# Writing out the outer batch loop of a graph attention stage on three engines

**Profiler page.** The page is one execution under the profiler, slowest core; times in us unless marked ns, Lnnn a source line. Parts: engine busy times, 40 slices in busy tenths (PEclk is TensorE's granted clock), DMA queues, the critical chain, the costliest instruction groups (busy, mean ns, idle before and its releaser), DMA issues. The chain is left out here.

```text
span 3709.4 us, 56564 instructions
## 1 busy us (share of the span) xinstructions
PE 2798.4 (75%) x13194; PEld 2305.2 (62%) x13195; DVE 1849.6 (50%) x4258; ACT 964.5 (26%) x3416; POOL 1719.5 (46%) x1811
## 2 busy tenths in 40 slices
PE   1477888878784999999995456666666666738999
PEld 0366666666562888888884345444545455538998
DVE  5324445445546111111115577777777777773444
ACT  0001100000010222222222243333333333325444
POOL 0677777777760222222220376666666666300000
PEclk9888889988886999999997778888888888857999
DMA  5333333333331212222224443333333333200000
GB/s 173 92 105 111 109 116 109 110 109 110 109 97 52 70 57 84 84 84 91 77 83 132 139 109 97 97 98 97 95 100 98 97 98 97 53 17 9 20 20 21
DMA packets 152197, 327.13 MB, mean 88 GB/s; under 512 B 38743, under 2 KB 89905, under 8 KB 147938
## 3 DMA queue, kind: packets, MB, share of 16 engines
q0 software_dynamic: 85824, 236.38, 22.7%
q1 hardware_dynamic: 59762, 83.04, 6.7%
q10 hardware_dynamic: 6480, 6.42, 0.5%
HBM read 286.42 MB, written 41.40 MB: 88 GB/s over the span
## 5 line engine op out<-in xcount | busy, mean ns | idle before, releaser
L633 POOL DMA_INDIRECT G<-g_rows,srcT x784 | 743.8, 949 | 468.4 <-issue 240.6
L633 POOL DMA_INDIRECT G<-h_rows,srcT x784 | 752.1, 959 | 251.8 <-issue 237.3
L1733 PE MATMUL pS<-G,O 128*128 x2336 | 637.5, 436 | 60.0 <-DVE O L1881 59.6
L817 PE MATMUL pS<-G,O 128*128 x2336 | 568.9, 407 | 141.4 <-SPq L804 108.8
L817 PEld LDWEIGHTS pS<-G,O 128*128 128x128 f32 x2336 | 476.4, 206 | 230.4 <-issue 151.8
L1733 PEld LDWEIGHTS pS<-G,O 128*128 128x128 f32 x2336 | 491.6, 214 | 200.5 <-issue 85.0
L1361 PE MATMUL pH<-XT,w1s 128*128 128x256 f32 x1728 | 383.4, 380 | 1.2 <-SPq L1332 1.2
L1371 PE MATMUL pY<-w2s,HE 128*128 128x256 f32 x1728 | 381.9, 379 | 0.0
L1361 PEld LDWEIGHTS pH<-XT,w1s 128*128 128x128 f32 x1728 | 329.4, 191 | 46.6 <-issue 1.6
L1386 ACT ACTIVATE HE<-pH,b1s 128x256 f32<-128x256 f32 x432 | 204.4, 473 | 583.2 <-PE pH L1361 583.2
L1293 POOL DMA_INDIRECT y_rows<-YE,yidx x108 | 109.3, 1012 | 527.0 <-DVE YE L1413 510.5
(11 more groups left out here) (302 smaller groups left out, 3526.6 us busy)
## 6 DMA issues: line engine op xcount, KB each, us to landing
w1s<-in_W_dram SPq DMA_DIRECT2D x16, 1024.0 KB, 4.9
w2s<-in_W_dram SPq DMA_DIRECT2D x16, 1024.0 KB, 7.8
G<-h_rows,srcT POOLq DMA_INDIRECT x784, 2.8
Y<-y_rows SPq DMA_DIRECT2D x49, 256.0 KB, 4.5
G<-g_rows,srcT POOLq DMA_INDIRECT x784, 2.8
g_rows<-OUT SPq DMA_DIRECT2D x49, 132.0 KB, 2.8
h_rows<-ACC SPq DMA_DIRECT2D x7, 896.0 KB, 5.5
X<-in_x_dram SPq DMA_DIRECT2D x1, 6144.0 KB
```

Of the source, the lines that this page charges most:

```text
L633: pool.indirect_dma_start(out=G[:, c % (ring * Q), 0:width], out_offset=None, in_=rows, in_offset=bass.IndirectOffsetOnAxis(ap=srcT[:, c:c ...
L817: mm = nc.tensor.matmul(pS[k][:, 0:W], O[:, k, q, :], G[:, bass.ds((s % R0) * Q + q, 1), :].rearrange("p a d -> p (a d)"), start=(q == 0), ...
L1733: mm = nc.tensor.matmul(pS[:, bass.ds((w % BANKS) * BANK, NR)], O[:, k, q, :], G[:, bass.ds((s % R) * Q + q, 1), 0:NR].rearrange("p a d -> ...
```

**Timings so far.**

- median of 3 runs: 3710.68 us (3703.63 to 3714.14)
- the profiled execution's own time: 3711.14 us
- its span, first to last instruction: 3709.4 us
- TensorE busy: 2798.4 us (75%)
- VectorE busy: 1849.6 us (50%)
- GpSimd busy: 1719.5 us (46%)
- ScalarE busy: 964.5 us (26%)
- mean granted TensorE clock: 0.873

**Task.**

```python
x_proj = (x @ W).reshape(n, H, D)                       # H = 8 heads of 32
e = alpha_src[row] + alpha_dst[col]
m = jax.ops.segment_max(e, col, num_segments=n)
e_exp = jnp.exp(e - m[col])
s = jax.ops.segment_sum(e_exp, col, num_segments=n)
att = e_exp / (s[col] + 1e-16)
out = jax.ops.segment_sum(att[:, :, None] * x_proj[row], col, num_segments=n)
```

**Change tried.**

`batches` no longer makes a hardware loop. All 49 batches are written out on the three engines that use it; the batch number is a constant in each copy. The inner loop over a batch's pairs stays as it is, and so do GpSimd's and SyncE's programs.

```diff
                     first()
-                    body(0, 0, 0, False, True)
-                    rounds = (z.NB - 2) // RB
-                    with eng.Fori(0, rounds) as i:
-                        for k in range(RB):
-                            body(i * RB + k + 1, (k + 1) % RB, i + (k + 1) // RB, True, True)
-                    for b in range(rounds * RB + 1, z.NB):
-                        body(b, b % RB, b // RB, True, b + 1 < z.NB)
+                    for b in range(z.NB):
+                        body(b, b % RB, b // RB, b > 0, b + 1 < z.NB)
                     last_items(z.NB - 1)
```

**Predicted.** VectorE's chain from one EX to the next was taken as the bound. From 3711.1 us, 29.8 (waits), 11.1 (registers) and 7 (clock) were taken off, giving 3663; its own range was 3650 to 3672, with rivals 3650 to 3690.

**Effect.** New time over old: 0.9894, so faster.

The changed kernel takes 3670.6 us (median of 4 runs, 3666.39 to 3674.8); the kernel before took 3709.24 us beside it (4 runs, 3703.63 to 3714.14). The ratio is 0.9894, with a 95% interval of 0.9881 to 0.9906: faster by 1.06%. The forecast was 3663 us and a range of 3650 to 3690.

The account below looks back on a forecast made before the run.

Parts of the forecast that it names:

- The ten waits: VectorE's idle time before EX at the outer loop's ten branches back, reloading code no longer held; would go, −29.8 us.
- late next: Once those waits go, ScalarE's copy would start with EX, some 0.3 us later than ordinarily; nothing counted.
- The register work: Constants for registers on all three engines, batches 3 to 44: 0.265 us a batch, −11.1 us, bounds 8 and 14.
- Code fetched in a straight line: TensorE and ScalarE now fetch new code all the time, VectorE as before; counted as nothing.
- no idle time of VectorE behind: Sign in the trace after: instruction packets all through the block, none followed by idle time of VectorE.
- TensorE's clock: Slow second bursts in long batches, 19 us in all; a third regained as the meeting moves, −7 us.
- Pair loops over a border: Rival: pair loops cut by a border of fetched pieces wait when going back; 3690, strictly read 3677; chance 0.08.
- The gathers: Rival: GpSimd's gathers, 20.3 us a batch, become the bound and a third of the gain is lost; 3679, chance 0.05.
- Straight-line fetching: Rival: VectorE's written-out code is fetched too late at 26 packets; 3740, slower from 1.8 us a packet; chance 0.04.

Follow-up runs that it names:

- v_only: The kernel before with batches written out on VectorE alone, TensorE and ScalarE keeping their loop of 11 rounds: 3672.42 us, ratio 0.9898.
- others_only: The kernel before with batches written out on TensorE and ScalarE, VectorE keeping its loop: 3716.18 us, ratio 1.0008.
- two_a_round: The kernel before with VectorE's loop alone cut to two batches a round, the ring's place in a register: 3692.55 us, ratio 0.9942.
- eight_a_round: The kernel before with loops of eight batches a round in place of four on all three engines: 3692.21 us, ratio 0.9944.
- shift64: The changed kernel with 64 tiny memsets on VectorE at the block's start, moving its later code by 64 instructions: 3672.32 us, ratio 0.9903.
- fed3: The changed kernel with three matmuls of no use behind each pair on TensorE: 3658.35 us, ratio 0.9853.

**Why the prediction was right, and where it was off.**

**The ten waits, −29.8 us.** Right in kind, place and size. 29.8 us were forecast; the row is gone, and 30.6 us with it. That it is VectorE's alone is shown by `v_only` and `others_only`; that it is code no longer held, not the branch, by `two_a_round` (22 branches back, none over 0.4 us, 7 packets fetched where 52 were) and by ScalarE's wait in `eight_a_round`. What I named as late next, ScalarE's copy, is not late in the changed kernel: it starts some 0.4 us ahead of EX.

**The register work, −11.1 us.** The term was right for the engine that counts, as long as a batch has no border on its path: one-pair batches without one last 17.55 us, as I had read from 45 and 46. On average one-pair batches got 0.17 us shorter and not 0.26, for the borders below. I also wrote that it takes in all three engines; it is VectorE's alone.

**"Code fetched in a straight line: nothing."** This term failed: I put it at nothing, and it cost some 5 us. The nearest row, batches 45 to 48, is too short a stretch to hold a border that shows, and I expected "no idle time of VectorE behind" the packets where there are 17 pauses. A pause is about 0.37 us, and it costs up to 0.7 where it comes at a bad moment and next to nothing where VectorE waits anyway. Counted in the changed kernel's trace: the 23 short batches lie on average 17.63 − 17.55 = 0.08 us above the bare one, 2 us in all. Of the long ones with a fast burst five last 25.4 us and three 26.05 to 26.15, 2 us. Of the long ones with a slow burst most last about 26.6 us, two last 27.03 and 27.04, and some 26.7 to 26.8, 1.4 us in all. I put all of this down to the borders; for a few of the batches no pause is visible. In the loop before, the pauses were all but hidden, so the cost is new.

**TensorE's clock, −7 us.** The sign was right and the size somewhat too large. Four slow bursts fewer (18 to 14), 1.0 to 1.1 us each, are 4 us. That the change as such brought them is not shown. The reason I gave was that fall and burst meet so often because the rounds are alike, and the runs don't bear it out: 16 of 22 are slow with `others_only`, 14 with `eight_a_round` and only 4 with `two_a_round`, which all keep regular rounds on VectorE; 11 with `v_only` and 12 with `shift64`, which is the changed kernel moved by 64 instructions. The idle time ahead of the second burst is needed for it: both kernels have it, and with `fed3`, which halves it, no second burst is slow. It isn't enough by itself, as the fast bursts behind the same idle time show. Why the share is what it is in each stays open, and part of the 4 us may be luck.

So 30.6 + 11.1 + 4 − 5 = 40.7 us, against 40.3 us in the block time and 39.2 between the two profiled executions.

**The rivals.** Pair loops over a border do not wait. The gathers did not become the bound; GpSimd still waits 84.1 us. Straight-line fetching did cost something, a fifth of the 1.8 us a packet from which it would have decided. The forecast's own range, 3650 to 3672, held the result, 1.4 us inside its upper end; that the range reached on to 3690 was for rivals that did not come true.

**What to carry to other kernels.**

Look for idle time before the first instruction of a loop's body, on one engine only, with "issue" as its reason and a packet of instructions inside it: that body is likely longer than what the engine holds. Either make the body shorter or write the loop out, on the engine that the others wait for; here, doing it on the other two brought nothing. A shorter body can need more register work (here that took half of the gain). And where a burst of matmuls comes after short idle time and its clock falls, a few matmuls of no use that fill half of that time may be worth more than they cost; too many delay the burst.

**What was not expected of the hardware.**

- A border between fetched pieces of code, crossed in a straight line, stops VectorE's sequencer for 0.35 to 0.39 us (17 times in the changed kernel's block).
- The wait at a branch back to code that isn't held was 2.8 to 3.4 us with a body of four batches and 2.9 to 3.3 with one of eight.
- Three matmuls of 256 columns, 1.46 us in 2.6 us of idle time, kept all 22 second bursts at 2.4 GHz, where 14 of 22 had a piece at 1.2 GHz.
